# A graph network kernel: layer 2 walks the tiles backwards, layers 2 and 3 open with four units whose parts are kept, one plain tile each

**Profiler page.** How to read it: one execution, slowest core, us unless ns; L and a number is a source line. 1 busy time by engine, 2 the same in 40 slices (tenths; PEclk the granted TensorE clock), 3 DMA queues, 4 the chain that set the end, 5 groups by cost and what they waited for, 6 DMA issues and landing times.

```text
span 2257.8 us, 26396 instructions
## 1 busy us (share of the span) xinstructions
PE 2143.8 (95%) x8386; PEld 1463.0 (65%) x8386; DVE 1871.4 (83%) x2805; ACT 1633.7 (72%) x2547; POOL 623.1 (28%) x217
## 2 busy tenths in 40 slices
PE   1999999999999999999999999999999999999997
PEld 0477657776577665776667766677656776577754
DVE  5498889978899788997899887988879988899754
ACT  4388775887769776797758977588865987756574
POOL 0001650026401272022710237002560016500264
PEclk9999999999999999999999999999999999999999
DMA  9244584437834476453855437544475445820101
GB/s 270 85 148 142 139 178 121 159 131 158 171 115 167 131 165 149 129 176 92 192 127 159 160 103 176 134 155 154 121 172 131 150 139 139 178 74 1 38 12 43
DMA packets 357722, 303.85 MB, mean 135 GB/s; under 512 B 25680, under 2 KB 316624, under 8 KB 357584
## 3 DMA queue, kind: packets, MB, share of 16 engines
q1 hardware_dynamic: 334608, 285.37, 46.9%
q10 hardware_dynamic: 22976, 16.79, 3.0%
HBM read 276.89 MB, written 25.17 MB: 134 GB/s over the span
## 4 chain that ended last, share of the span: by engine, by line
PE 74%; DVE 20%; issue 2%; DMA 1%; SPq 1%; POOL 1%; ACT 1%; ACTq 0%; DVEq 0%; POOLq 0%
PE ps_z L1049 17%; PE ps_z L942 9%; PE ps_z L944 9%; PE ps_z L946 9%; PE ps_z L935 8%; DVE a_lo L736 8%; PE ps_e L1033 5%; PE ps_e L1035 4%; PE ps_e L1037 4%; DVE ps_e L756 3%; DVE xs_lo L721 2%; PE ps_z L1196 2%; PE ps_e L957 2%; DVE prob L869 2%; DVE feat L760 2%
## 5 line engine op out<-in xcount | busy, mean ns | idle before, releaser
L736 DVE TENSOR_TENSOR a_lo<-adj_t,a_hi 128x1024 fp32r<-128x1024 f32 x602 | 723.4, 1223 | 61.5 <-ACT a_hi L504 60.7
L504 ACT ACTIVATE a_hi<-adj_t 128x1024 fp32r<-128x1024 f32 x538 | 556.6, 1051 | 165.2 <-PE ps_z L946 163.8
L1083 POOL TENSOR_TENSOR prob<-prob,adj_t 128x2048 f32<-128x2048 f32 (+1 forms) x128 | 479.2, 3744 | 257.4 <-ACT prob L614 257.4
L1049 PE MATMUL ps_z<-prob,h_norm 128*128 128x512 f32 x1024 | 459.7, 593 | 11.6 <-issue 10.4
L942 PE MATMUL ps_z<-a_hi,xs_lo 128*128 128x512 f32 x1204 | 418.0, 428 | 23.5 <-DVE a_lo L736 14.3
L1072 POOL TENSOR_TENSOR feat<-feat,bias 128x512 f32<-128x512 f32 x32 | 98.3, 3073 | 1083.9 <-DVE xs_lo L721 1083.9
L944 PE MATMUL ps_z<-a_hi,xs_hi 128*128 128x512 f32 x1204 | 373.5, 391 | 0.0
L946 PE MATMUL ps_z<-a_lo,xs_hi 128*128 128x512 f32 x1204 | 371.3, 390 | 0.0
L1049 PEld LDWEIGHTS ps_z<-prob,h_norm 128*128 128x128 f32 x1024 | 192.9, 189 | 215.6 <-issue 206.0
L942 PEld LDWEIGHTS ps_z<-a_hi,xs_lo 128*128 128x128 f32 x1204 | 213.7, 189 | 115.6 <-issue 67.3
L668 DVE STREAM_TRANSPOSE adj_t<-stage 128x1024 f32<-128x1024 f32 x224 | 269.1, 1226 | 18.1 <-POOL prob L1083 13.3
(11 more groups left out here) (99 smaller groups left out, 2177.7 us busy)
## 6 DMA issues: line engine op xcount, KB each, us to landing
deg_rows<-in_adj_dram SPq DMA_DIRECT2D x224, 512.0 KB, 4.4
stage<-in_adj_dram SPq DMA_DIRECT2D x896, 128.0 KB, 3.3
first<-in_adj_dram SPq DMA_DIRECT2D x32, 256.0 KB, 14.1
first<-in_adj_dram ACTq DMA_DIRECT2D x32, 256.0 KB, 13.6
x_dram<-feat SPq DMA_DIRECT2D x32, 256.0 KB, 2.4
feat<-in_x_dram SPq DMA_DIRECT2D x60, 128.0 KB, 3.8
h_dram<-h_rows SPq DMA_DIRECT2D x40, 192.0 KB, 2.2
h_in<-h_dram ACTq DMA_DIRECT2D x120, 64.0 KB, 3.2
```

What stands on the lines that cost most here:

```text
L504: nc.scalar.activation(a_hi[BUFFER[u]][:], half_columns(t, h), ACT.Copy).then_inc(s_hi_act, 1)
L736: nc.vector.tensor_tensor(a_lo[BUFFER[u]][:], half_columns(t, h), a_hi[BUFFER[u]][:].bitcast(F32), ALU.subtract).then_inc(s_lo, 1)
L1049: last = nc.tensor.matmul(ps_z[g], h_norm[t % 2][:], natural(prob[t % RINGC][:], g), start=t == 0, stop=t == T - 1)
L1083: nc.gpsimd.tensor_tensor(r, r, adj_t[:, t, cols], ALU.mult).then_inc(s_prob, 1)
```

**Starting point.**

| what | value |
|---|---|
| time, median of 3 | 2261.62 us (2259.75 to 2264.53) |
| profiled execution: time / span | 2259.62 / 2257.8 us |
| PE busy | 2143.8 us (95%) |
| DVE busy | 1871.4 us (83%) |
| ACT busy | 1633.7 us (72%) |
| granted PE clock, share of full | 0.995 |
| chain that ended last | PE 74%, DVE 20% |
| loading 512 KB of rows, issue to landing (median) | 4.4 us |
| one ACT sum over such a piece (mean) | 1.047 us |
| DVE `a_lo`, one unit (mean, count) | 1.223 us, 602 |
| ACT `a_hi`, one unit (mean, count) | 1.051 us, 538 |

**Computes.**

```python
deg = sum(adj, -1); dinv = (deg + EPS) ** -0.5
gcn(x, W, b, act) = act((dinv[:, None] * adj * dinv[None, :]) @ x @ W + b)
h = gcn(x, W1, b1, relu) + x
h = gcn(h, W2, b2, relu) + h
x = gcn(h, W3, b3, None) + h
# attention
h = x @ W_w.T + W_b
e = (h @ A) @ h.T; e = e + e.T
a = softmax(where(adj > 0, e, -9e15), axis=1) * adj
hp = relu(a @ h)
c = concat([x, hp], -1) @ gate_w + gate_b
out = c * x + (1 - c) * hp
```

**Change tried.** Layer 2 takes the tiles from 15 to 0, and layers 1 and 2 end in such an order of halves that the last four units of one layer are units 1 to 4 of the next. These four use the parts left in their buffers, so that neither ACT nor DVE makes them again (in the first graph layer 2 makes them, since its layer 1 had no parts). Layers 2 and 3 keep one plain tile each instead of two, and DVE makes two of a layer's `a_hi` instead of four. The first eight row sums of the next graph move into layer 1, with loads that ACT issues into one buffer, one after the other. The square root and Newton steps of the next graph's scale move from the attention stage to the end of layer 3, and so do the first two masks.

```diff
+EARLY_ROWS = 8
+def row_buffer(d):
+    return ROW_BUFS - 1 if d < EARLY_ROWS else (d - EARLY_ROWS) % ROW_BUFS
...
+ORDER = (tuple(range(T)), tuple(reversed(range(T))), tuple(range(T)))
+KEPT = 4
+ENDS_FIRST = (1, 0, 0)
+CHUNK_ORDER = ((3, 2, 1, 0), (0, 1, 2, 3), (0, 1, 2, 3))
 def unit_order():
     order = []
     for layer in range(L):
-        order += [(layer, t, h) for t in range(T - AHEAD) for h in range(2)]
-        order += [(layer, t, h) for h in range(2) for t in range(T - AHEAD, T)]
+        tiles, last = ORDER[layer], T - AHEAD
+        first = ENDS_FIRST[layer - 1] if layer > 0 else 0
+        start = 0
+        if layer > 0:
+            order += [(layer, tiles[0], first)] + [(layer, t, 1 - first) for t in reversed(tiles[:KEPT])]
+            order += [(layer, t, first) for t in tiles[1:KEPT]]
+            start = KEPT
+        order += [(layer, t, h) for t in tiles[start:last] for h in (first, 1 - first)]
+        order += [(layer, t, h) for h in (ENDS_FIRST[layer], 1 - ENDS_FIRST[layer]) for t in tiles[last:]]
     return order
...
-NATIVE = ((1, 4, 7, 10, 13), (2, 9), (2, 9))
-SPLIT_TILES = [(layer, t) for layer in range(L) for t in range(T) if t not in NATIVE[layer]]
+def position(layer, t):
+    return ORDER[layer].index(t)
+def chunk_position(layer, g):
+    return CHUNK_ORDER[layer].index(g)
+def units_of(layer, h):
+    return [u for u, (k, _, half) in enumerate(UNITS) if k == layer and half == h]
+NATIVE = ((1, 4, 7, 9, 11), (9,), (6,))
...
+KEPT_UNIT = [layer > 0 and 1 <= u % UL <= KEPT for u, (layer, _, _) in enumerate(UNITS)]
+MADE = [SPLIT_UNIT[u] and not KEPT_UNIT[u] for u in range(NU)]
+MADE_FIRST = [SPLIT_UNIT[u] and u >= UL and (u < 2 * UL or not KEPT_UNIT[u]) for u in range(NU)]
...
+for u in range(NU):
+    if KEPT_UNIT[u]:
+        BUFFER[u] = BUFFER[UNITS.index((UNITS[u][0] - 1,) + UNITS[u][1:])]
-HI_DVE_UNITS = tuple(layer * UL + since for layer in (1, 2) for since in (3, 11, 16, 27))
+HI_DVE_UNITS = tuple(layer * UL + since for layer in (1, 2) for since in (15, 26))
...
-SPLIT_AT = 6
+SPLIT_AT = {5: 4, 7: 5, 9: 6, 11: 7, 13: 8, 15: 9, 16: 10, 17: 11, 18: 12, 19: 13, 20: 14, 21: 15}
...
-SUM_SPANS = ((1, 4, 32, 0, 14), (2, 4, 31, 14, DEG_UNITS))
+SUM_SPANS = ((0, 2, 32, 0, EARLY_ROWS), (1, 4, 32, EARLY_ROWS, 20), (2, 4, 31, 20, DEG_UNITS))
...
+DEGREES_AT = 2 * UL + 30
...
+        def load_early(act, b, d):
+            t, h = d // DEG_PARTS, d % DEG_PARTS
+            if b > 0 or d > 0:
+                act.wait_ge(s_deg, DEG_UNITS * b + d)
+            act.dma_start(deg_rows[row_buffer(d)][:], adj[b + 1, t * P:(t + 1) * P, h * PART:(h + 1) * PART]
+                          ).then_inc(s_rows[row_buffer(d)], 16)
...
+            summed = loaded = 0
             for u in range(NU):
                 layer, since = UNITS[u][0], u % UL
+                if more and summed == loaded < EARLY_ROWS:
+                    load_early(act, b, loaded)
+                    loaded += 1
...
-                if HI_ON_ACT[u] and (end or layer > 0):
+                if HI_ON_ACT[u] and made(b)[u]:
                     make_hi(act, b, end, u)
                 while more and summed < SUMMED_BY.get(u, 0):
                     sum_rows(act, b, summed)
                     summed += 1
+            if more:
+                degree_root(act, b + 1)
+                nc.scalar.activation(warm[:], wb_col[:, 0:1], ACT.Exp)
             move_z(act, b, end, L - 1, 2)
...
-            if more:
-                degree_root(act, b + 1)
-                nc.scalar.activation(warm[:], wb_col[:, 0:1], ACT.Exp)
...
                     if since == 1:
-                        make_lo(dve, b, u)
+                        if made(b)[u]:
+                            make_lo(dve, b, u)
                         epilogue(dve, b, layer - 1, 1)
                     if since in EPILOGUE_AT:
                         epilogue(dve, b, layer - 1, 2 + EPILOGUE_AT.index(since))
-                    if 0 <= since - SPLIT_AT < T - TG:
-                        split_x_lo(dve, b, layer, since - SPLIT_AT + TG)
+                    if since in SPLIT_AT:
+                        split_x_lo(dve, b, layer, SPLIT_AT[since])
+                if more and u == DEGREES_AT:
+                    degrees(dve, b)
...
-                if SPLIT_UNIT[u] and (layer == 0 or since >= 2):
+                if made(b)[u] and (layer == 0 or since >= 2):
                     make_lo(dve, b, u)
             for g in range(G):
                 epilogue(dve, b, L - 1, g)
-            if more:
-                degrees(dve, b)
+                if more and g == 1:
+                    for i in range(NEWTON):
+                        newton_step(dve, b + 1, i)
             for g in range(G):
+                if g == 0:
+                    make_mask(dve, b, 0)
...
+                if g == 0:
+                    make_mask(dve, b, 1)
...
-            make_mask(0)
-            make_mask(1)
...
-                if more and t == 0:
-                    for i in range(NEWTON):
-                        newton_step(dve, b + 1, i)
...
-            pe.wait_ge(s_lo, SPLIT_PER_GRAPH * b + rank(u) + 1 - SKIPPED_UNITS)
+            if made(b)[u]:
+                pe.wait_ge(s_lo, parts_made(b, u))
...
-            first_products(0, late)
-            first_products(1, late).then_inc(s_unit, chunk_done(0, 0) + 1)
-            first_products(2, late)
+            first_products(3, late)
+            first_products(2, late).then_inc(s_unit, chunk_done(0, 3) + 1)
+            first_products(1, late)
             weight_z(pe, 0, False, 0, 0)
-            first_products(3, late).then_inc(s_unit, UL - chunk_done(0, 0) - 1)
+            first_products(0, late).then_inc(s_unit, UL - chunk_done(0, 3) - 1)
```

More of the change, by code:

```diff
@@ L68, with row_parts_in @@
 ROW_BUFS = 3
+EARLY_ROWS = 8
+def row_buffer(d):
+    return ROW_BUFS - 1 if d < EARLY_ROWS else (d - EARLY_ROWS) % ROW_BUFS
+def row_parts_in(i, upto):
+    return [d for d in range(upto) if row_buffer(d) == i]
 def rows_landed(b, d):
-    i = d % ROW_BUFS
-    return len(range(i, DEG_UNITS, ROW_BUFS)) * b + d // ROW_BUFS + 1
+    i = row_buffer(d)
+    return len(row_parts_in(i, DEG_UNITS)) * b + len(row_parts_in(i, d + 1))
 SHARED = (0, 1, 2, 3, T - 2, T - 1)
 AHEAD = 7
+ORDER = (tuple(range(T)), tuple(reversed(range(T))), tuple(range(T)))
+KEPT = 4
+ENDS_FIRST = (1, 0, 0)
+CHUNK_ORDER = ((3, 2, 1, 0), (0, 1, 2, 3), (0, 1, 2, 3))
 def unit_order():
@@ L91, with made, parts_made, among @@
 UL = NU // L
-NATIVE = ((1, 4, 7, 10, 13), (2, 9), (2, 9))
-SPLIT_TILES = [(layer, t) for layer in range(L) for t in range(T) if t not in NATIVE[layer]]
+def position(layer, t):
[5 more added lines that the diff above has]
+NATIVE = ((1, 4, 7, 9, 11), (9,), (6,))
+SPLIT_TILES = [(layer, p) for layer in range(L) for p in range(T) if ORDER[layer][p] not in NATIVE[layer]]
 SPLIT_UNIT = [t not in NATIVE[layer] for layer, t, _ in UNITS]
-SPLIT_PER_GRAPH = sum(SPLIT_UNIT)
-SKIPPED_UNITS = sum(SPLIT_UNIT[:UL])
+KEPT_UNIT = [layer > 0 and 1 <= u % UL <= KEPT for u, (layer, _, _) in enumerate(UNITS)]
+MADE = [SPLIT_UNIT[u] and not KEPT_UNIT[u] for u in range(NU)]
+MADE_FIRST = [SPLIT_UNIT[u] and u >= UL and (u < 2 * UL or not KEPT_UNIT[u]) for u in range(NU)]
 SKIPPED_TILES = T - len(NATIVE[0])
+def made(b):
+    return MADE if b > 0 else MADE_FIRST
 def rank(u):
-    return sum(SPLIT_UNIT[:u])
+    return sum(MADE[:u])
 RING3 = 19
 EARLY, LATER = (4, 1, 2, 0), (4, 1, 2, 0, 3)
-BUFFER = [None if not SPLIT_UNIT[u] else EARLY[rank(u) % 4] if u < RING3 else LATER[rank(u) % 5]
-          for u in range(NU)]
-HI_DVE_UNITS = tuple(layer * UL + since for layer in (1, 2) for since in (3, 11, 16, 27))
-HI_ON_DVE = [u in HI_DVE_UNITS for u in range(NU)]
[L118 to L121, removed]
+BUFFER = [None if not MADE[u] else EARLY[rank(u) % 4] if u < RING3 else LATER[rank(u) % 5] for u in range(NU)]
+for u in range(NU):
+    if KEPT_UNIT[u]:
+        BUFFER[u] = BUFFER[UNITS.index((UNITS[u][0] - 1,) + UNITS[u][1:])]
+HI_DVE_UNITS = tuple(layer * UL + since for layer in (1, 2) for since in (15, 26))
+HI_ON_DVE = [u in HI_DVE_UNITS for u in range(NU)]
+HI_ON_ACT = [not HI_ON_DVE[u] for u in range(NU)]
+assert all(MADE[u] for u in HI_DVE_UNITS)
+def parts_made(b, u, chosen=(True,) * NU):
+    def among(units, upto):
+        return sum(1 for v in range(upto) if units[v] and chosen[v])
+    if b == 0:
+        return among(MADE_FIRST, u + 1)
+    return among(MADE_FIRST, NU) + among(MADE, NU) * (b - 1) + among(MADE, u + 1)
 EPILOGUE_AT = (3, 5)
@@ L158, in before, with split_tiles @@
     return max((v for v in range(u) if BUFFER[v] == BUFFER[u]), default=None)
[L161 to L168, removed]
+def split_tiles(layer, p):
+    return sum(1 for s in SPLIT_TILES if s <= (layer, p))
 def last_unit(layer, t):
@@ L377, in load_rows @@
         def load_rows(sp, b):
-            for d in range(DEG_UNITS):
+            for d in range(EARLY_ROWS, DEG_UNITS):
```

(119 more changed lines are left out.)

**Predicted.** The prediction took PE, busy for 95% of the span, to bound the layers. Gains of 32 us less 18 us lost in the first graph left 14 us gained, hence 2247 us, with a range of 2234 to 2260.

**Effect.** The edit hardly moved the run time (+0.36%).

The changed kernel took 2270.3 us (median of 20 runs, 2262.65 to 2278.09) against 2261.76 us of the kernel before (2259.39 to 2266.04). The ratio is 1.0036, with a 95% interval of 1.0026 to 1.0046: slower by 8.5 us, where 2247 us had been forecast. The profiled execution took 2271.15 us, over a span of 2269.4 us.

What follows compares the result with a forecast made beforehand.

Steps and rivals of the forecast that it cites:

- the price of the early sums behind the first graph: In graphs after the first: the prediction charged the early sums 18 us in the first graph only, saying it happens once.
- Four plain units become split in each graph: PE, units in the layers: four units a graph go from plain to split, 4 x 0.34 us in 8 graphs, about 11 us.
- DVE is relieved: Openings of layers 2 and 3: fewer DVE copies remove some 10 of PE's 14.3 us of waiting for `a_lo`.
- the scale leaves the attention stage: Start of attention: with Newton steps and masks moved away, about 11 of 12.4 us of waits for masked scores go.
- In the first graph ACT passes seven loads and sums ahead of the first move out of PSUM: First graph: 7 x 5.5 = 38 us delay the move from 103.2 to about 124; PE stands some 18 us, once.
- the rival: Layer 1, other seven graphs: early sums hold ACT about 3 us each, gains halve, about 2264 us; no separate chance given.

**Why the prediction was wrong.**

The changed kernel is 8.5 us slower (2270.3 us against 2261.76) because the eight row sums of the next graph that it moves into layer 1 cost more there than the whole rest of the change saves. By the profiles they cost about 39 us: 14.2 us of waiting at the end of the first graph's opening, 2.5 behind it, and 22 in layer 1 of the six middle graphs, as waits of PE and a lower granted clock behind them. The other stages give back 34. Shown: with the early sums alone the kernel before took 2306.39 us instead of 2260.16; and with the first graph's sums put back and the others' first load held back by four units the changed kernel took 2239.75 us. The step of the prediction that failed is the price of the early sums behind the first graph, which its sum put at nothing.

- Four plain units become split in each graph, DVE is relieved and the scale leaves the attention stage: 32 us were forecast. The size came out (layers 2, 3 and attention of a middle graph became 1.0, 2.2 and 0.8 us shorter, 4 us together, and 32 / 8 = 4), but partly by luck. The prediction booked the early sums only as a cost, and yet the gain hangs on them: with all sums back in layers 2 and 3 the changed kernel took 2257.4 us, just 2.8 less than the kernel before, because ACT, with 18 sums in layer 3, held that layer at 52.3 us instead of 49.2. The prediction had not seen that the faster layer 3 would meet ACT. The parts were also less exact: waits for `a_lo` fell by 4.3 us instead of 10, and waits at the start of attention by 10.4, of which some 2 came back one product later.
- In the first graph ACT passes seven loads and sums ahead of the first move out of PSUM, and PE stands for 18 us: the mechanism was right, the size too high. A load and sum took 5 us and not 5.5, and PE stood for 14.15 us. The first weight product did start 18.7 us later (125.1 instead of 106.4), but the other 4.4 us lie in the opening stage of the profiled execution, which ran at a lower granted clock before any early sum; in the kernel before with the early sums alone the product came 14.6 us later. The forecast left out that PE's granted clock falls while it stands; it was 0.50 until 130.9 us, and layer 2 of that graph took 2.5 us longer. With the first graph's sums put back the kernel took 2255.68 us.
- The early sums also hold ACT up in layer 1 of the other graphs, by about 3 us each: this was only the rival, and here the forecast failed, since the sum left it out. Layer 1 became 3.3 to 4.8 us longer in each of six graphs, 24.7 us together. (By its own terms the rival, with 18 us, 21 us and half of the 32, comes to 2285 us; the 2264 that it gives leaves the 21 out.) Its mechanism was another as well: not ACT at its sums, but the load itself. 512 KB leave ACT's queue while pieces of the next `adj` that are needed before the handover are still on their way; at the handover to the third graph pieces landed 5.6 us after their issue instead of 4.0, DVE's transposes wait for them, the relu behind them comes late, and PE waits 3.1 to 4.3 us instead of 1.2, which is 15 us over six graphs. Behind each of these waits PE's granted clock fell to 0.50, and the first two units took 4.4 to 4.5 us instead of 3.25: another 7. The last 2.4 us fit another part of the change: layer 1 of the last graph, which has no early sums, is also 0.4 us longer than before. ACT's waits for pieces cost PE nothing more there; its waits for `a_lo` in layer 1 were 0.3 us in all six graphs. Only when the first load was held back did they show: PE's wait at the handover returned to 1.2 us in every graph and its clock stayed at 1.00, some 23 us, but waits for `a_lo` in layer 1 rose to 5.8 us, and the time fell by 15.9. Whether ACT's waits or its sums cause these was not tested by itself.

The sum with these terms, from the profiled runs: +18.7 (14.2 of waiting, 4.4 in the opening) and +2.5 for the first graph, +24.7 for layer 1 of six graphs, -6 and -15 for layers 2 and 3, -7 for attention, and -6 for the last graph make +12, where the spans differ by 11.6 us.

The Trainium skill, page "DMA: Bandwidth & Descriptors", section "Queues, rings and completion order", says that each DMA engine takes turns between the queues that have work for it. The traces agree as far as they go: with a load on ACT's queue beside them, loads on SP's queue took 5.6 us to land instead of 4.0; the turns themselves no trace here shows.

**What to carry to other kernels.**

Work moved into an engine's idle time is not free when it waits for a transfer: the engine then stands, in order, ahead of whatever comes next, so look at each stage in which the loop runs, the first one too, where the surrounding work may be missing. Ask also which transfers are under way at the moment of the new load, and whether an in-order engine on the critical path waits for them; here four units of delay were worth 16 us. A wait can cost more than it lasts: look at the granted clock behind it. Before a stage is credited with its gain, look at the engine that is second there: ACT, 92% busy in layer 3 with 18 sums, took back 3 us as soon as its load returned.

**What the runs showed of the hardware.**

- After 14.15 us of waiting, eight 128x128 matmuls on PE took 2.08 us, and the same eight 1.05 us 7 us later. The granted clock was 0.50 from two us into the wait until six us behind it. The prediction had priced only the wait.
- Behind six waits of 3.1 to 4.3 us the granted clock also fell to 0.50, and two units took 4.4 to 4.5 us instead of 3.25. The fall came between just before and 1.3 us after PE had gone on, so that PE ran slow although it was busy again. Behind waits of 1.2 us at the same place the clock stayed at 1.00.
- With one load of 512 KB from ACT's queue beside them, 128 KB loads on SP's queue took 5.6 us to land instead of 4.0 (`adj`) and 5.6 instead of 3.5 (`x`); with that load held back, 3.8 and 3.1. When no other queue moved data, at the end of the first graph's opening, such a load landed after 3.8 us, so a chain of load and sum through one buffer took 5 us a piece.
